# Delta rule stage and expert stage of a two-block decoder: preparing the next group among the products of this one, gram by heads, and a second expert layer by tokens

## The chip, the cores and the metric

The kernel runs on one core of one Trainium2 chip. The metric is the time of one execution on the device, in microseconds (us). TensorE (PE) multiplies matrices; its loads of the stationary operand are shown apart, as PEld. VectorE (DVE), ScalarE (ACT) and GpSimd (POOL) do the elementwise work, and SyncE (SP) starts the transfers.

## What is computed

x is 8 sequences of 256 tokens of 128 channels, in fp32. Block 0 is self-attention with LoRA and rotary positions, cross-attention and an int8-quantised linear layer, each followed by a residual and a layer norm. Block 1 is a gated delta-rule layer, causal cross-attention and a layer of 16 experts. The change is in the first and the last of block 1:

```python
# delta-rule layer: 4 heads of 32 channels
q = silu(causal_conv4(x @ Wq)); k = silu(causal_conv4(x @ Wk)); v = silu(causal_conv4(x @ Wv))
beta = sigmoid(x @ Wb)
q, k = l2norm(q), l2norm(k);  vb = v * beta;  kb = k * beta
# by chunks of tokens: A = -(kb @ k.T) below the diagonal, T = inverse of (I - A)
u = T @ vb;  w = T @ kb
# along the chunks: u_i = u_i - w_i @ S;  o_i = q_i @ S + (q_i @ k_i.T, lower) @ u_i;  S += k_i.T @ u_i
short = fir5(v);  long = fir64(v)         # depthwise, causal
o = gate-weighted sum of short, long, o and v, then RMS norm and Wo
...
# experts: two of 16 for a token, weights cw (zero for the others)
logits = x @ Wg + bg + bias;  cw = softmax of the two largest
h_e = relu(x @ W1_e + b1_e)               # 128 to 256
out = sum over e of cw_e * (h_e @ W2_e + b2_e)   # 256 to 128
x = layernorm(x + out)
```

## The kernel before

The 2048 tokens are worked on in four groups (G = 4) of two sequences, which is 512 tokens or four tiles of 128 (NT = 4). PE writes to four banks or pairs of banks of PSUM: bkA, bkB, bkC and bkD. Each engine runs a queue that is written out by hand, and semaphores order the queues among each other.

The first part runs self-attention, cross-attention and the linear layer in a pipeline of steps (step_pe and its like). Its last steps hold only the tail: the quantised product (L762 turns the quantised rows), the normalisation (L944 to L975), and a turn of the result back to channels (L702). At the end VectorE multiplies the conv weights out (L1375).

The delta stage follows, one group after another (delta_pe, delta_act, delta_pool, delta_dve, delta_sp). For one group:

- Preparation. PE computes conv and projection together, 16 products in bkB (L254), and the logits of beta (L259). ACT takes exp (L458) and silu into qkv (L460). PE turns the values to channels (L264), ACT copies them into vTp (L462), PE does the short FIR, 20 products in bkD (L271). SP writes the values out (L445). POOL squares q and k (L496), VectorE sums them (L520), ACT takes the root (L464), VectorE refines it in a Newton step and scales (L522 to L533), POOL multiplies beta into v and k (L499, L501).
- Gram. PE turns keys (L277, into bkC), scaled keys and queries (L283, into bkA). VectorE spreads the keys over four tiles kz that are zero outside one head (L546), ACT copies the rest to kT (L467), PE multiplies (L291, bkB), VectorE masks each tile into MT (L549).
- Inverse. Diagonal blocks of 32 are copied out (L471, L555), VectorE makes the first factors (L559, L561, L564), POOL masks the levels (L505, L507). Four levels follow. In each, PE makes 128 small products X (banks bkC, bkD) and 128 small products Y (bkB), both at L300; ACT copies X into Xs (L475), and VectorE subtracts Y and turns the result (L569, L571). All work on 32x32 blocks, in two halves of the heads. Then T is copied into full tiles (L481 and its like on VectorE), and PE makes G from it (L324, bkB).
- Z. Four rounds of products (L337, bkA) with a subtraction by VectorE after each but the last (L584).
- State. PE's products L343 to L364 with VectorE's steps (L588 to L597) carry the state over the chunks and write d_tm.

The long FIR (L399) ends this part. The second part holds the gate of the delta layer, cross-attention, and the experts (experts_pe). There 64 turns run, 16 experts for each of 4 groups. In each, up_pe makes the first layer (L2005), ACT adds the bias and applies ReLU (L2119), spread_pe spreads the expert's share over all partitions (L2013), VectorE multiplies the hidden layer by it (L2075), and down_pe adds up the second layer with channels on the partitions (L2025). After a group's last expert the sum is copied and turned back to tokens.

Of the kernel before, what the change touches and what calls it, by code (L numbers as in the profile page):

```python
# [7 lines left out]
BF16 = mybir.dt.bfloat16  # L8
# [79 lines left out]
def decoder(nc, A, out):  # L88

    ctx = ExitStack()  # L90
    with ctx:
# [25 lines left out]
        lora = sb("lora", [8, NLORA])  # L117
# [10 lines left out]
        def row(name):  # L128
# [73 lines left out]
        qkn = sb("qkn", [P, NT, 2 * NH, DV], life=first)  # L202
        vkb = sb("vkb", [P, NT, 2, NH, DV], life=first)
        vb, kb = vkb[:, :, 0], vkb[:, :, 1]
        kT = sb("kT", [P, NT, 2 * P], life=first)
        kz = sb("kz", [P, 2, NH, P], life=first)
# [12 lines left out]
        zb = qkv[:, :, 0:2 * P].rearrange("p t (a h d) -> p t a h d", a=2, h=NH)  # L219

        uz = sq[:, :, :, :].rearrange("p t (a h) d -> p t a h d", a=2)
# [7 lines left out]
        PER.update({"D.z": 1, "D.qkv": 1, "D.ez": 1, "D.silu": 1, "D.beta": 2, "D.sq": 1, "D.ss": 1,  # L229
                    "D.qkn": 1, "D.vkb": 2, "D.tr": NT + 1, "D.trc": NT, "D.kz": NT * NH,  # L230
                    "D.gram": NT, "D.msk": NT, "D.cm": LEVELS - 1, "D.lt": 1, "D.mmX": 2 * NU * (LEVELS - 1), "D.tc": 2 * LEVELS + 2,
                    "D.tcT": 2 * (LEVELS - 1), "D.expA": 8, "D.expD": 8, "D.xs": 2 * (LEVELS - 1),
                    "D.mmY": 2 * NU * (LEVELS - 1), "D.g": NT, "D.mmZ": 2 * NU, "D.zz": 2 * (NU - 1) + 1, "D.uz": 3,
                    "D.state": 3, "D.Sbd": 1, "D.o": 2, "D.oc": 2,
                    "D.vT": 1, "D.vTc": 1, "D.sh": 1, "D.shc": 1, "D.root": 1, "D.r0": 1, "D.newton": 4})
# [8 lines left out]

        def delta_pe(pe, k, i):
            xTp = XT[:, k * GB:(k + 1) * GB, :]
            pe.wait_ge(sem("T.free"), LAST_OF_FIRST)
            if k:
                pe.wait_ge(*at("D.oc", Now(k - 1), 2))
                pe.wait_ge(*at("D.uz", Now(k - 1), 3))  # L250
            for t in range(NT):
                for j in range(TAPS):
                    c = j + (t % 2) * P
                    mm = nc.tensor.matmul(bkB[:, t // 2, t % 2, 0:3 * P], xTp[:, t // 2, c:c + P], conv_bc[:, j, :],  # L254
                                          start=j == 0, stop=j == TAPS - 1)
            mm.then_inc(sem("D.qkv"), 1)
            for t in range(NT):
                c = TAPS - 1 + (t % 2) * P
                mm = nc.tensor.matmul(bkD[:, t * NH:(t + 1) * NH], xTp[:, t // 2, c:c + P], dw("Wb"), start=True, stop=True)  # L259
            mm.then_inc(sem("D.z"), 1)  # L260

            pe.wait_ge(*at("D.silu", i, 1))
            for t in range(NT):
                mm = nc.tensor.transpose(bkC[:, t * P:(t + 1) * P], qkv[:, t, 2 * P:3 * P], ident)  # L264
            mm.then_inc(sem("D.vT"), 1)

            pe.wait_ge(*at("D.vTc", i, 1))
            for t in range(NT):
                for j in range(SHORT):
                    c = j + (t % 2) * P  # L270
                    mm = nc.tensor.matmul(bkD[:, t * P:(t + 1) * P], vTp[:, t // 2, c:c + P], dw("short")[:, j * P:(j + 1) * P],  # L271
                                          start=j == 0, stop=j == SHORT - 1)
            mm.then_inc(sem("D.sh"), 1)
            pe.wait_ge(*at("D.qkn", i, 1))
            pe.wait_ge(*at("D.vkb", i, 2))
            for t in range(NT):
                mm = nc.tensor.transpose(bkC[:, t * P:(t + 1) * P], qkn[:, t, NH:2 * NH, :].rearrange("q h d -> q (h d)"), ident)  # L277
            mm.then_inc(sem("D.tr"), 1)
            for t in range(NT):
                if t >= 2:  # L280
                    pe.wait_ge(*at("D.trc", i, t - 1))
                for n, a in enumerate((kb[:, t, :, :], qkn[:, t, 0:NH, :])):
                    mm = nc.tensor.transpose(bkA[:, t % 2, n * P:(n + 1) * P], a.rearrange("q h d -> q (h d)"), ident)  # L283
                mm.then_inc(sem("D.tr"), 1)
            for t in range(NT):
                pe.wait_ge(*at("D.trc", i, t + 1))
                pe.wait_ge(*at("D.kz", i, NH * (t + 1)))
                if t >= 2:
                    pe.wait_ge(*at("D.msk", i, t - 1))
                for h in range(NH):  # L290
# [4 lines left out]
            def block_products(bank, left, right, done):  # L295

                for m in range(NT * NH // 2):
                    for n in range(NU):
                        r = slice(BLK * n, BLK * (n + 1))
                        mm = nc.tensor.matmul(bank[r, m, :], left[r, m, :], right[r, m, :], start=True, stop=True, skip_group_check=True)  # L300
                        if m == NT * NH // 2 - 1:
# [2062 lines left out]
```

## Time and profile before

| | |
|---|---|
| time, median of 3 runs | 1507.74 us (1497.52 to 1511.58) |
| the profiled execution | 1495.01 us, its span 1493.2 us |
| mean clock granted to PE over the span | 0.833 of full speed |
| PE busy, products | 1083.5 us (73%), 12238 instructions |
| PE busy, weight loads | 684.3 us (46%), 12238 instructions |
| DVE busy | 713.5 us (48%) |
| ACT busy | 526.2 us (35%) |
| POOL busy | 169.5 us (11%) |

The profile shows one execution. A span runs from its first to its last instruction, and a busy time is the sum of what an engine's instructions took. A row of a timeline gives start, duration, engine, line, operation, the tile written and the tiles read, the size of PE's stationary operand, shapes, and the number of instructions drawn together; in brackets stands how long the engine was idle before it and what ended that. "issue" there means that nothing the profile shows was waited for. The full clock of PE is 2.4 GHz, and the half 1.2 GHz.

### The profile page before, as it was taken

The numbers are of one execution on the slowest core, as the hardware profiler recorded it, in microseconds if no ns is written. First come the engines' busy times: TensorE is split into PE (matmuls) and PEld (weight loads), VectorE is DVE, ScalarE is ACT, GpSimd is POOL, SyncE is SP. The second block draws the span as 40 slices with busy tenths as digits, with TensorE's granted clock in tenths as the row PEclk, the third lists the DMA queues.
The fourth block names the chain that finished last, engine by engine and source line by source line (L and its number), as shares of the span: only waits on it lengthen the run. The fifth ranks groups of instructions, "written<-read, shape, count | busy, mean of one in ns | idle before, by whom it ended". The sixth has DMA issues, their size and how long they took to land. (4 is left out here: it accounts for less than half of the span.)

```text
span 1493.2 us, 28452 instructions
## 1 busy us (share of the span) xinstructions
PE 1083.5 (73%) x12238; PEld 684.3 (46%) x12238; DVE 713.5 (48%) x1703; ACT 526.2 (35%) x786; POOL 169.5 (11%) x130
## 2 busy tenths in 40 slices
PE   4787777777375965966867465345687799999997
PEld 2455544443254855756657333123455543333332
DVE  2457667886843142152142226654467744334243
ACT  1355666656221021021211122322365553333332
POOL 1111111100212030030030111211011000000000
PEclk9999999998695885776877756556699989999999
DMA  5523232220030000000030310611132000000000
GB/s 153 106 65 65 59 68 60 60 44 2 7 120 4 8 15 4 7 15 3 22 51 2 103 32 29 139 44 22 32 67 65 2 1 0 1 7 7 0 8 7
DMA packets 42304, 56.30 MB, mean 38 GB/s; under 512 B 3386, under 2 KB 38971, under 8 KB 39363
## 3 DMA queue, kind: packets, MB, share of 16 engines
q1 hardware_dynamic: 42178, 54.48, 15.7%
q8 instruction: 97, 1.59, 0.4%
q14 instruction: 29, 0.23, 0.1%
HBM read 39.79 MB, written 14.68 MB: 36 GB/s over the span
## 5 line engine op out<-in xcount | busy, mean ns | idle before, releaser
L869 DVE TENSOR_REDUCE mx<-bkA 128x4 f32<-128x512 f32 (+1 forms) x192 | 200.5, 1044 | 125.4 <-PE bkA L798 89.0
L1029 ACT ACTIVATE wide<-bkB 128x1024 f32<-128x1024 f32 x192 | 163.0, 880 | 102.6 <-PE bkB L835 70.9
L2119 ACT ACTIVATE pair<-bkB,MW 128x512 f32<-128x512 f32 x128 | 86.8, 687 | 166.9 <-PE bkB L2005 139.1
L2075 DVE TENSOR_TENSOR pair<-pair,bkA 128x1024 f32<-128x1024 f32 x64 | 77.6, 1219 | 126.7 <-PE bkA L2013 126.7
L2005 PE MATMUL bkB<-XT,MW 128*128 128x512 f32 x256 | 126.8, 617 | 0.0
L2025 PE MATMUL bkC<-pair,MW 128*128 128x512 f32 x256 | 121.4, 597 | 5.9 <-DVE pair L2075 5.9
L2025 PEld LDWEIGHTS bkC<-pair,MW 128*128 128x128 f32 x256 | 46.5, 189 | 64.6 <-issue 44.0
L822 PE MATMUL bkB<-nmT,sel 64*128 64x256 bf16 (+1 forms) x768 | 73.1, 270 | 0.3 <-ACT nmT L1021 0.3
L2005 PEld LDWEIGHTS bkB<-XT,MW 128*128 128x128 f32 x256 | 43.2, 188 | 45.8 <-issue 45.8
L790 PE MATMUL bkA<-ops 48*128 48x256 bf16 (+1 forms) x384 | 38.2, 282 | 32.0 <-DVE mx L869 26.8
L702 PE MATMUL bkD<-W,wide 128*128 128x128 f32 x16 | 4.5, 434 | 74.1 <-DVE wide L1604 74.1
L300 PE MATMUL bkB<-Xs,TcT 32*32 32x32 f32 x2048 | 35.3, 237 | 28.8 <-issue 28.8
L569 DVE TENSOR_TENSOR Tc<-Tc,bkB 128x256 f32<-128x256 f32 x32 | 13.5, 421 | 89.1 <-PE bkB L300 89.1
L254 PE MATMUL bkB<-conv_bc,XT 128*128 128x384 f32 x128 | 51.0, 565 | 2.5 <-issue 1.7
L790 PE MATMUL bkA<-pair 48*128 48x256 bf16 (+1 forms) x384 | 35.6, 265 | 22.6 <-DVE mx L869 19.5
L1082 POOL TENSOR_TENSOR ops<-ops,ups 128x512 f32<-128x512 f32 x22 | 25.5, 1157 | 212.5 <-ACT ups L1052 212.5
L856 PE MATMUL bkC<-wide,ops 128*32 128x256 f32 (+1 forms) x768 | 49.2, 378 | 0.0
L856 PE MATMUL bkC<-wide,pair 128*32 128x256 f32 (+1 forms) x768 | 48.6, 374 | 0.1
L300 PEld LDWEIGHTS bkB<-Xs,TcT 32*32 32x32 f32 x2048 | 31.6, 150 | 31.0 <-issue 31.0
L337 PE MATMUL bkA<-qkv,pair 128*128 128x64 f32 x384 | 43.5, 275 | 0.0
L337 PEld LDWEIGHTS bkA<-qkv,pair 128*128 128x128 f32 x384 | 43.2, 192 | 0.0
L720 PE MATMUL bkD<-XT,W 128*128 128x512 f32 x48 | 36.4, 850 | 7.3 <-DVE ups L905 5.9
(328 smaller groups left out, 2025.0 us busy)
## 6 DMA issues: line engine op xcount, KB each, us to landing
stack_scratch<-ups SPq DMA_DIRECT2D x24, 384.0 KB, 2.5
ops<-stack_scratch SPq DMA_DIRECT2D x84, 64.0 KB
pair<-stack_scratch SPq DMA_DIRECT2D x84, 64.0 KB
ops<-in_taps SPq DMA_DIRECT2D x2, 2048.0 KB, 11.2
MW<-in_MW SPq DMA_DIRECT2D x4, 1024.0 KB, 17.3
ops<-stack_scratch SPq DMA_DIRECT2D x12, 192.0 KB
pair<-stack_scratch SPq DMA_DIRECT2D x12, 192.0 KB
W<-in_W SPq DMA_DIRECT2D x1, 2179.0 KB, 8.8
```

Of the source, the lines that this page charges most:

```text
L254: mm = nc.tensor.matmul(bkB[:, t // 2, t % 2, 0:3 * P], xTp[:, t // 2, c:c + P], conv_bc[:, j, :], start=j == 0, stop=j == TAPS - 1)
L300: mm = nc.tensor.matmul(bank[r, m, :], left[r, m, :], right[r, m, :], start=True, stop=True, skip_group_check=True)
L337: mm = nc.tensor.matmul(Z_bank[:, t, :, h, :], (LT if n + 1 < NU else TTf)[:, m, :], (zb if n else vkb)[:, t, :, h, :], start=True, stop=True)
L790: mm = nc.tensor.matmul(o[a][:, hh, :], stk[r, 0, 2 * u + hh, c0:c0 + P], stk[r, 1, 2 * u + hh, b * S:b * S + kw], start=hh == 0, stop=not ...
L822: nc.tensor.matmul(o[a][:, hh, :], sel16[r, 2 * u + hh, :], nmT[r, :, :].rearrange("c t q -> c (t q)")[:, q0:S], start=hh == 0, stop=False ...
L856: mm = nc.tensor.matmul(bkC[32 * c:32 * c + 32, uu * S + q0:(uu + 1) * S], vaug2[s % 2][:, 2 * b + kt, a * HG + 2 * u + hh, :], pT[:, n % ...
L869: nc.vector.tensor_reduce(mx[:, b, qt, :, 2 * u:2 * u + 2], bkA[:, :, 0:2 * kw].rearrange("q a (h k) -> q a h k", h=2), AX.X, ALU.max).the ...
L1029: nc.scalar.activation(pT[:, n % 2, kt, :, 0:wd], bkB[:, kt, :, 0:wd], ACT.Exp, scale=SCALE).then_inc(sem("A.exp"), 1)
L2005: nc.tensor.matmul(bank_b(bkB[:, n % 2, f, :]), MW[:, c:c + P], x_of(STEPS2 + g), start=True, stop=True).then_inc(sem("M.up"), 1)
L2025: mm = nc.tensor.matmul(bkC[:, :], MW[:, c:c + P], hT[:, n % 2, f, :], start=False, stop=e == NE - 1 and f == HID - 1, skip_group_check=True)
L2075: nc.vector.tensor_tensor(hT[:, n % 2, :, :], hr[:, n % 2, :, :], bkA[:, n % 2, :].rearrange("p (o t) -> p o t", o=1).to_broadcast([P, HID ...
L2119: nc.scalar.activation(hr[:, n % 2, f, :], bkB[:, n % 2, f, :], ACT.Relu, bias=mw("eb1")[:, 2 * (n % NE) + f:2 * (n % NE) + f + 1]).then_i ...
```

## The change

In the delta stage the preparation of group g + 1 is cut up and placed among the products of group g. Four of its conv products go behind the grams, twelve go one by one behind the halves of the first three levels, the logits of beta behind the third level, the value transposes behind the first round of Z, and the short FIR behind the second and the third. The other engines get their parts at the matching places of their queues. Group 0's preparation goes into the last two steps of the first part. Two sets of qkn and vkb take turns. The gram is one product for each tile and head, from 32 rows of one tile kq that holds keys, scaled keys and queries, and the spread keys kz are gone. Masks, diagonal copies and first factors run in two halves, and so do the copies of T. Banks are shared out anew.

In the experts the second layer is multiplied with the tokens on the partitions: four token tiles times two halves of the hidden layer, each with a stationary operand of its own. VectorE adds it, weighted by the token's share, to a sum in SBUF that begins with the residual and the weighted biases. Spreading the shares, their split into three bf16 parts and the turn back at a group's end are gone.

```diff
 def delta_pe(pe, g, i):
+    pe.wait_ge(*at("D.shc", i, 1))
     pe.wait_ge(*at("D.qkn", i, 1))
     pe.wait_ge(*at("D.vkb", i, 2))
...
     for t in range(NT):
+        for n, a in enumerate((qkn[:, t, NH:2 * NH, :], vkb[:, t, 1, :, :], qkn[:, t, 0:NH, :])):
+            mm = nc.tensor.transpose(turn_to(t)[:, n * P:(n + 1) * P], a.rearrange("q h d -> q (h d)"), ident)
...
         for h in range(NH):
-            mm = nc.tensor.matmul(bkB[:, t % 2, h // 2, h % 2 * 2 * P:(h % 2 + 1) * 2 * P], kz[:, t % 2, h, :], kT[:, t, :],
-                                  start=True, stop=True)
-        mm.then_inc(sem("D.gram"), 1)
+            r = quadrant(h)
+            nc.tensor.matmul(gram_bank(t, h)[:, t % 2 * 2 * P:(t % 2 + 1) * 2 * P], kq[r, t, 0:P], kq[r, t, P:3 * P],
+                             start=True, stop=True, skip_group_check=True).then_inc(sem("D.gram"), 1)
...
+    follows = g + 1 < G
+    if follows:
+        for n in range(4):
+            conv_pe(pe, g + 1, n)
     for l in range(1, LEVELS):
         for a in range(2):
...
             block_products(X_bank(a), Cl[:, l - 1, half(a), :], Tc[:, half(a), :], sem("D.mmX"))
+            if follows and l < TAPS:
+                conv_pe(pe, g + 1, 4 * l + a)
         for a in range(2):
...
             block_products(Y_bank(a), TcT[:, half(a), :], Xs[:, half(a), :], sem("D.mmY"))
+            if follows and l < TAPS:
+                conv_pe(pe, g + 1, 4 * l + a + 2)
+        if follows and l == TAPS - 1:
+            betas_pe(pe, g + 1)
...
+    if follows:
+        pe.wait_ge(*at("D.silu", Now(g + 1), 1))
     for n in range(NU):
...
+        if g + 1 < G and n == 0:
+            values_turn_pe(pe, g + 1)
+        if g + 1 < G and n in (1, 2):
+            short_pe(pe, g + 1, 2 * n - 2)
+            short_pe(pe, g + 1, 2 * n - 1)
...
 def delta_act(act, g, i):
...
+    if g + 1 < G:
+        betas_act(act, g + 1)
...
+    if g + 1 < G:
+        silu_act(act, g + 1)
     for t in (2, 3):
         act.wait_ge(*at("D.g", i, t + 1))
...
+    if g + 1 < G:
+        values_turn_act(act, g + 1)
+        root_act(act, g + 1)
...
 def delta_dve(dve, g, i):
...
+        if g + 1 < G and n == 0:
+            squares_dve(dve, g + 1)
+        if g + 1 < G and n == 1:
+            normal_dve(dve, g + 1)
+    if g + 1 < G:
+        short_dve(dve, g + 1)
...
 @block.tensor
 for s in range(STEPS2 + 3):
     step_pe(pe, s)
+    if s == STEPS2:
+        for n in range(NT * TAPS):
+            conv_pe(pe, 0, n)
+        betas_pe(pe, 0)
+    if s == STEPS2 + 1:
+        values_turn_pe(pe, 0)
+        for t in range(NT):
+            short_pe(pe, 0, t)
...
 @block.scalar
 for s in range(STEPS2 + 3):
     step_act(act, s)
+    if s == STEPS2:
+        betas_act(act, 0)
+        silu_act(act, 0)
+        root_act(act, 0)
+    if s == STEPS2 + 1:
+        values_turn_act(act, 0)
...
 def down_pe(pe, n):
-    pe.wait_ge(sem("M.h"), n + 1)
-    for f in range(HID):
-        mm = nc.tensor.matmul(bkC[:, :], MW[:, c:c + P], hT[:, n % 2, f, :], start=False, ...)
+    pe.wait_ge(sem("M.relu"), 2 * n + 2)
+    if n >= 2:
+        pe.wait_ge(sem("M.acc"), NT * (n - 1))
+    for t in range(NT):
+        for f in range(HID):
+            c = MAT["W2"][0] + (e * HID + f) * P
+            mm = nc.tensor.matmul(bkA[:, n % 2, t * P:(t + 1) * P], hr[:, n % 2, f, t * P:(t + 1) * P], MW[:, c:c + P],
+                                  start=f == 0, stop=f == HID - 1, skip_group_check=True)
     mm.then_inc(sem("M.dn"), 1)
...
 def weighted_dve(dve, n):
-    nc.vector.tensor_tensor(hT[:, n % 2, :, :], hr[:, n % 2, :, :], bkA[:, n % 2, :] ..., ALU.mult).then_inc(sem("M.h"), 1)
+    for t in range(NT):
+        nc.vector.scalar_tensor_tensor(out=acc[:, g % 2, t, :], in0=bkA[:, n % 2, t * P:(t + 1) * P], scalar=cw[:, g, t, e:e + 1],
+                                       in1=acc[:, g % 2, t, :], op0=ALU.mult, op1=ALU.add).then_inc(sem("M.acc"), 1)
...
 def relu_act(act, n):
-            act.wait_ge(sem("M.h"), n - 1)
+            act.wait_ge(sem("M.dn"), n - 1)
```

## Rows read from the trace of the kernel before

**Rows 1.** Windows by stage: us, busy (count) PE/PEld/DVE/ACT/POOL, PE clock, DMA share, GB/s.

```profile
409.00:826.30 417.30, 296.54 (x5432) 257.84 (x5432) 134.39 (x272) 68.13 (x120) 58.03 (x33) 0.74 0.08 23
...
1210.50:1484.30 273.80, 267.28 (x671) 104.04 (x664) 102.29 (x205) 96.98 (x147) 0.00 (x0) 1.00 0.01 3
```

**Rows 2.** Timeline, hand-over from group 0 to group 1's key transposes.

```profile
511.67 12.62 PE L254 MATMUL bkB<-conv_bc,XT 128*128 128x384 f32 x32 [0.56 <-issue]
...
529.56 1.89 POOL L496 TENSOR_TENSOR sq<-qkv 128x1024 f32<-128x1024 f32 x1 [72.28 <-ACT qkv L460]
...
531.26 7.13 PE L271 MATMUL bkD<-DW,vTp 128*128 128x128 f32 x40 [0.68 <-ACT vTp L462]
...
538.22 0.60 PE L277 MATMUL bkC<-W,qkn 128*128 128x128 f32 x4
```

**Rows 3.** Timeline, all engines, group 1, from the masks to the T copies.

```profile
549.47 1.23 DVE L549 TENSOR_TENSOR wide<-bkB,DW 128x1024 f32<-128x1024 f32 x1 [1.02 <-PE bkB L291]
...
552.02 0.69 DVE L559 TENSOR_TENSOR Xs<-Bc,DW 128x512 f32<-128x512 f32 x1 [0.42 <-ACT Bc L471]
552.74 1.63 DVE L561 TENSOR_TENSOR TcT<-DW,Xs 128x512 f32<-128x512 f32 x1
...
555.00 1.07 PE L300 MATMUL bkC<-Tc,Cl 32*32 32x32 f32 x64 [5.58 <-DVE Tc L564]
...
558.80 1.51 PE L300 MATMUL bkB<-Xs,TcT 32*32 32x32 f32 x97 [1.45 <-issue]
...
585.12 1.26 ACT L481 COPY pair<-TcT 32x512 f32<-32x512 f32 x2 [4.79 <-DVE TcT L571]
```

**Rows 4.** Page, parts 3 and 5 (queue: packets, MB; groups: busy, mean ns).

```profile
q8 instruction: 97, 1.59, 0.4%
...
L2025 PEld LDWEIGHTS bkC<-pair,MW 128*128 128x128 f32 x256 | 46.5, 189 | 64.6 <-issue 44.0
```

**Rows 5.** Windows inside group 1: conv, block products, G, Z, state step.

```profile
511.60:524.30 12.70, 12.63 (x35) 7.38 (x35) 0.00 (x0) 0.00 (x0) 0.00 (x0) 0.83 0.08 23
555.00:585.00 30.00, 15.81 (x1024) 14.79 (x1024) 6.83 (x17) 2.98 (x8) 7.42 (x4) 0.50 0.02 4
587.70:592.80 5.10, 5.09 (x32) 5.09 (x33) 1.38 (x2) 0.58 (x1) 0.00 (x0) 0.68 0.02 3
592.80:607.50 14.70, 14.51 (x131) 14.37 (x129) 4.13 (x6) 1.32 (x3) 0.00 (x0) 1.00 0.00 1
607.90:618.90 11.00, 10.39 (x46) 9.96 (x46) 1.27 (x3) 0.41 (x2) 0.00 (x0) 0.50 0.00 0
```

**Rows 6.** Timeline of PE, end of the first part and group 0.

```profile
395.02 0.61 PE L762 MATMUL bkD<-ident,xq 128*128 128x128 bf16 x4 [7.46 <-DVE xq L995]
...
408.96 1.63 PE L254 MATMUL bkB<-conv_bc,XT 128*128 128x384 f32 x2 [0.77 <-DVE conv_bc L1375]
...
433.10 0.60 PE L277 MATMUL bkC<-W,qkn 128*128 128x128 f32 x4
```

**Rows 7.** Timeline of PE, one expert.

```profile
1312.73 0.59 PE L2025 MATMUL bkC<-pair,MW 128*128 128x512 f32 x1
...
1313.57 1.99 PE L2005 MATMUL bkB<-XT,MW 128*128 128x512 f32 x4
1315.39 1.88 PE L2025 MATMUL bkC<-pair,MW 128*128 128x512 f32 x4
...
1317.52 1.99 PE L2005 MATMUL bkB<-XT,MW 128*128 128x512 f32 x4
```

**Rows 8.** Timeline of PE, runs with a new stationary tile in each pass.

```profile
199.35 1.16 PE L730 MATMUL bkD<-W,cT_all 128*128 128x128 f32 x8
...
596.43 10.88 PE L337 MATMUL bkA<-qkv,pair 128*128 128x64 f32 x96
```

**Rows 9.** Timeline of PE's weight loads, start of the long FIR.

```profile
830.92 1.32 PEld L399 LDWEIGHTS bkB<-ops,ups 128*32 128x32 f32 x64 [0.20 <-issue]
```

**Rows 10.** Timeline of VectorE, end of the FFN of the first block.

```profile
400.90 1.12 DVE L1001 SCALAR_TENSOR_TENSOR ups<-bkD,xs,W 128x128 f32<-128x128 f32 x4
```

More of the change, by code:

```diff
@@ new lines, in betas_pe, with values_turn_pe @@
+        def betas_pe(pe, g):
+            for t in range(NT):
+                c = TAPS - 1 + (t % 2) * P
+                mm = nc.tensor.matmul(bkA[:, 0, 3 * P + t * NH:3 * P + (t + 1) * NH], XT[:, g * GB + t // 2, c:c + P], dw("Wb"),
+                                      start=True, stop=True, skip_group_check=True)
+            mm.then_inc(sem("D.z"), 1)
+        def values_turn_pe(pe, g):
+            pe.wait_ge(*at("D.silu", Now(g), 2))
+            if g:
+                pe.wait_ge(*at("D.xs", Now(g - 1), 2 * (LEVELS - 1)))
+            else:
+                pe.wait_ge(sem("A.ov"), CORE["ov"] * STEPS2)
+            for t in range(NT):
+                mm = nc.tensor.transpose(bkC[:, t * P:(t + 1) * P], qkv[:, t, 2 * P:3 * P], ident)
+            mm.then_inc(sem("D.vT"), 1)
@@ new lines, in short_pe @@
+        def short_pe(pe, g, t):
+            if t == 0:
+                pe.wait_ge(*at("D.vTc", Now(g), 1))
+                pe.wait_ge(*at("D.ez", Now(g), 1))
+            for j in range(SHORT):
+                c = j + (t % 2) * P
+                mm = nc.tensor.matmul(short_bank(g)[:, t * P:(t + 1) * P], vTp[:, t // 2, c:c + P], dw("short")[:, j * P:(j + 1) * P],
+                                      start=j == 0, stop=j == SHORT - 1)
+            if t == NT - 1:
+                mm.then_inc(sem("D.sh"), 1)
@@ new lines, in betas_act, with silu_act @@
+        def betas_act(act, g):
+            i = Now(g)
+            act.wait_ge(*at("D.z", i, 1))
+            nc.scalar.activation(ez, bkA[:, 0, 3 * P:3 * P + NT * NH], ACT.Exp, scale=-1.0).then_inc(sem("D.ez"), 1)
+        def silu_act(act, g):
+            i = Now(g)
+            act.wait_ge(*at("D.qkv", i, 1))
+            if g:
+                act.wait_ge(sem("v_out"), 16 * g)
+                act.wait_ge(*at("D.vkb", Now(g - 1), 1))
+                act.wait_ge(*at("D.qkn", Now(g - 1), 1))
+            for n, bank in ((1, bkA[:, :, :]), (0, bkB[:, 1, :, :])):
+                nc.scalar.activation(qkv[:, 2 * n:2 * n + 2, :], bank[:, :, 0:3 * P], ACT.Silu).then_inc(sem("D.silu"), 1)
@@ new lines, in delta_act @@
+        def delta_act(act, g, i):
+            for t in (0, 2):
+                act.wait_ge(*at("D.tr", i, t + 1))
+                nc.scalar.copy(kq[:, t, :], turn_to(t)[:, 0:3 * P]).then_inc(sem("D.trA"), 1)
+            for a in range(2):
+                act.wait_ge(*at("D.msk", i, 5 if a else 2))
+                for n in (0, 1):
+                    r = quadrant(n)
+                    nc.scalar.copy(Bc[r, half(a), :], MT[r, 2 * a:2 * a + 2, :, r].rearrange("p t h c -> p (t h) c")).then_inc(sem("D.expA"), 1)
@@ L1859, in shares_pe @@
             for t in range(NT):
-                mm = nc.tensor.transpose(bkD[0:NE, t * P:(t + 1) * P], cw[:, t, :], ident)
-            mm.then_inc(sem("T.full"), 1)
-        def share_parts_pe(pe, s):
-            spare_bank(pe, "cp", s)
-            pe.wait_ge(*at("M.rt", Now(group(s)), 24))
-            for t in range(NT):
-                mm = nc.tensor.transpose(bkD16[0:3 * NE, t * P:(t + 1) * P], cp[:, t, :, :].rearrange("q j e -> q (j e)"), ident16[:, :])
+                mm = nc.tensor.transpose(bkD[0:NE, t * P:(t + 1) * P], cw[:, group(s), t, :], ident)
             mm.then_inc(sem("T.full"), 1)
@@ L2027, in down_pe @@
             mm.then_inc(sem("M.dn"), 1)
-        def out_pe(pe, g):
-            pe.wait_ge(sem("M.oT"), g + 1)
-            turn_pe(pe, ("eT", g), [oT[:, t * P:(t + 1) * P] for t in range(NT)])
         def experts_pe(pe):
```

630 lines of the change are left out of this document (307 added, 323 removed).

## The prediction

> **What bounds the kernel now.** I read the views in this order. First the windows by stage: the delta stage takes 417.3 us with TensorE (PE) busy 296.54 of them, the expert stage 273.8 with PE busy 267.28 [rows 1]. The change touches these two and hardly the others. Then the timeline of one group of the delta stage: group 1's conv products start at 511.67, 0.56 after the last products of group 0 ("issue", no engine was waited for), and its key transposes at 538.22. These 26.5 us are a chain of one engine at a time: conv (12.62), betas, silu, value transposes, squares beside the short FIR (1.89, 7.13), norms [rows 2]. Then the block products: from 555.00 to 585.12, 30 us, at the half clock, PE busy 15.81 [rows 3, 5]. What ends its idle time there is no other engine: the rows say "issue", 1.45 us before a run of 97. The instruction queue of PE moved 1.59 MB in 97 packets [rows 4], for 24476 instructions (12238 products and as many weight loads): 252 to a packet, 126 pairs. PE stops about every 127 pairs, so it waits there for its own instructions. Before the first stop 159 products ran in this group (64, 64, 31), more than one packet, so one packet lies ahead. PE runs through a packet in about 2.0 us (126 at 1.51/97), and the next came 1.45 after that, 3.4 us after PE stepped into the last one: a stop is what the run leaves over of the transfer. Last the expert timeline: one expert every 3.95 us (1317.52 - 1313.57), PE always occupied: four passes of 512 columns up, four down, and the spread in what is left [rows 7]. (Each fp32 product shows as two passes.)
>
> The sum is made against the profiled execution, 1495.0 us (span 1493.2 and 1.8 around it). It is the fastest of the four times shown; their mean is 1503, the median of the three runs 1507.7. I take the sum off 1503.
>
> **The change, part by part.**
> Preparation of groups 1 to 3. The chain of 26.5 us leaves the hand-over [rows 2]: 3 x 26.5 = 79.5 us off. Its work goes to three places.
>
> The conv products: 4 of 16 go behind the grams, where PE waits for the masks (free); 12 go between block products, 24 passes a group. The conv run took 12.62 for 32 passes, 0.394 each [rows 2]: 9.5 us. They change the tile shape from 32x32 to 128x128 and back, 24 times; at a change of shape the loads of the long FIR show 0.20 idle [rows 9]: 4.8 us. The cover is the idle time of PE in the block products, 30.0 - 15.81 = 14.2, three of four levels of it: 10.6. A slower packet leaves less to wait for, so most fits; 14.3 - 10.6 = 3.7 is left, and I take 5 for imperfect fit. Bounds: 0 if all of it fits, and 20 if no stop shrinks and the clock stays at its half (a mean clock of 0.83 over the conv run [rows 5] is a third of the time at half: 0.33 a pass at full clock, 0.66 at half; 24 x 0.66 = 15.8, plus 4.8). Three groups: +15, from 0 to +60.
>
> Silu, exp and the root are queued on ScalarE (ACT) behind the last Xs copies, behind the T copies and behind the LT copies. Silu waits for nothing late; behind it queue the LT copies of tiles 2 and 3, which wait for G products of about 5 us anyway [rows 5]. PE waits for silu before Z (bank bkA), also not late. GpSimd's squares and scaling, VectorE's reduction and Newton steps lie between Z steps, beside some 20 us of PE, Z with 14.7 [rows 5] and the 5.0 below. At nothing, covered by the Z products; from the squares to the transposes they took 538.22 - 529.56 = 8.7 [rows 2], and uncovered they would cost that a group. First the row: the identity subtraction L561 took 1.63 while GpSimd's L505 ran, its like L559, which began before it, 0.69 [rows 3]. The Trainium skill, page "SBUF — State Buffer", section "SBUF: two separate sides", has this as a rule: a VectorE operation with both inputs in SBUF and a GpSimd operation that reads SBUF exclude each other for a whole instruction. By it the norms moved beside GpSimd could each be held up once, up to the 1.89 of the squares; by the rows they lie under the Z products, and the sum is the same unless that cover goes.
>
> The value transposes and the short FIR go between Z steps, which keep PE full [rows 5]: 40 passes at the Z pace, 10.88/96 = 0.113 us [rows 8], are 4.5, with the four transposes 5.0 a group: +15; at the pace of [rows 2], 7.13 and 0.60 for four transposes, it is +23.
>
> Values go out on SyncE's queue (SP) after silu, ahead of the delta write; nothing waits late for it.
>
> Gram by heads. From the first transpose to the first block product it took 555.00 - 538.22 = 16.8. Now: turning and copying about 3, grams 1, masks for as many elements as before 4 x 1.23 = 4.9, and diagonal copies and first factors, which took 555.00 - 550.70 = 4.3 [rows 3] and come now in halves; with waits 14. The second half decides, since Y of half 0 stands behind X of half 1 in PE's order. The rows hold no four-fold row tiling of 256 columns; if heads run one after another, it costs 3 more. So -2.8 a group, four groups: -11, between 0 and -24. T copies by halves let G start before the second half is copied: -2 of the 2.6 between 585.12 and 587.7, four groups -8, between 0 and -12.
>
> Preparation of group 0 moves into the end of the first part. There PE stood idle for 7.46 us before 395.02, since 387.6 [rows 6]. Conv, 12.6 us, fills more than this hole: it ends at about 400.2, betas 401.2; the squares start 17.9 after conv does [rows 2], at 405.5, end at 407.4, and with the reduction the root stands at about 410. Until then the last group's quantised product (L762), its copy on ACT behind silu and root, and the norm on VectorE behind the squares are all queued: they start 15 us late. They took 13.9 us to the first conv (395.02 to 408.96); now some of the norms lie among them, 2.5 as an estimate (from the root, some 3.5 us after 529.56, to 538.22 they took 5, part of it GpSimd's). The first key transpose comes at about 426.5 instead of 433.10: -6.5, between 0 and -12.
>
> Delta in all: -79.5 + 15 + 15 - 11 - 8 - 6.5 = -75.
>
> Experts. The up passes stay: 4 x 0.43 = 1.72 (a single 512-column pass shows 0.59, four in a row 1.88, so three steps are 1.29 and the tail after the last step 0.16). The spread goes with its change-overs, 3.95 - 8 x 0.43 = 0.51 [rows 7]. Down becomes 16 passes of 128 columns, each with its own weights: streaming alone 0.107; the rows with a new stationary tile in each pass give 0.113 at 64 columns and, less the tail, (1.16 - 0.16)/8 = 0.125 at 128 [rows 8]. I take 0.113: 1.81. With 0.1 of change-over the expert takes 3.63: -0.32, times 64 = -21. Bounds: 0.107 with nothing (3.43, -33) and 0.125 with 0.2 (3.92, -2). VectorE's four weighted sums are 0.28 each, 1.12 [rows 10] beside 3.63 of PE, so they stay hidden; ReLU on ACT waits for down products two experts back, as it waited for VectorE. The turning back of each group and the share parts go: -4.
>
> Sum: -75 - 21 - 4 = -100, so 1503 - 100 = 1403, from the profiled time 1395; I say 1400. All ends added: 1350 to 1505.
>
> **The rivals.**
> A: the stops don't shrink, because a packet is asked for only when PE has run out. Then conv and switches come on top, 14.3 to 20 a group instead of 5: +36, 1436. For it: the stops are nearly alike. Against it: 159 products ran before the first one.
> B: conv keeps PE full among the block products, and the clock, which stood at half there while PE was half idle, and was full in Z with PE occupied [rows 5], rises. Then the excess is 0 (-15), G runs at 0.113 a pass instead of 5.1 us for 32 (-1.5 x 4) and the state step, 11.0 at the half clock, takes some 4 less in one group: -25, 1375.
> C, slower: the weight loads of the down passes are not covered. Each pass then costs its stream and its load as recorded, 0.107 + 0.189 [rows 4], 0.183 above the 0.113: 1024 passes x 0.183 = +187, 1587. It turns the change into a loss from a pace of 0.113 + 100/1024 = 0.21 us a pass. Against it: 0.113 and 0.125 in the rows with a load for each pass [rows 8]. The Trainium skill, page "TensorE: Matmul & The Clock Gate", section "Part 3: Packing small matmuls — row/col tiling", says that weight loads overlap matmuls in flight only where the row groups differ, and here they are the same 128 rows. By that rule C would be the case; the Z rows, also on 128 rows, do not bear it out.
> D: the preparation doesn't hide: its chain after conv, 538.22 - 524.3 = 14 us [rows 2], ends after the state step. It would give back 10 in three groups: 1430. It has 33 us from the T copies on, so hardly.
>
> **How the numbers follow.** Forecast 0.48, A 0.22, B 0.22, C 0.04, D 0.04. The range takes in A, B and D with their spread: 1355 to 1450; C and the worst ends are left out. One per cent, 15 us, is about what this measurement can tell from no change. Below 1493 (1507.7 less 15) lie the forecast, A, B and D almost wholly: 0.93 faster, 0.03 within, 0.04 slower.
>
> **What would show it.** After: no run of conv between two groups' d_tm; key transposes within 1 us of it; groups of about 85 us (from group 0's key transposes to group 1's it was 538.22 - 433.10 = 105 [rows 2, 6]); block products still stopping at "issue" but for less; Z with short FIR about 20 us; 3.6 us an expert. I am wrong if conv lengthens the block products by more than 10 us a group, if PE idles in Z for silu or norms, if L762's successor comes after 412, or if down passes stand 0.2 us apart.

## The result, and the profile after

The changed kernel takes 1372.64 us (median of 5 runs, 1361.42 to 1377.93) beside 1501.66 for the kernel before on the same chip (1490.28 to 1511.58): a ratio of 0.9128, 95% interval 0.9057 to 0.9198. I had said 1400, from 1355 to 1450. The gain is 129 us where the sum had 100.

The page of the changed kernel, parts 1 and 3:

```profile
span 1370.9 us, 30098 instructions
...
PE 1024.3 (75%) x12934; PEld 718.3 (52%) x12934; DVE 696.3 (51%) x1858; ACT 519.0 (38%) x798; POOL 169.6 (12%) x134
...
q8 instruction: 103, 1.69, 0.5%
```

PE has 696 passes more and is busy 59 us less. (The rows count passes, two for each fp32 product and one for a transpose: the 64 small products of a row are 32 products of the kernel, and the 128 X and 128 Y of a level are 64 and 64.) The windows say where the 122.3 us of span went (columns as in [rows 1]; from the first block product to G in groups 0 to 3, Z of groups 0 and 1, the stretch between delta stage and experts, the experts):

```profile
436.79:474.37 37.58, 25.80 (x1056) 17.02 (x1057) 12.14 (x28) 8.18 (x20) 9.29 (x5) 0.82 0.16 51
519.03:553.54 34.51, 25.17 (x1057) 16.75 (x1057) 12.14 (x28) 8.18 (x20) 9.29 (x5) 0.85 0.01 4
598.93:632.75 33.82, 24.62 (x1056) 16.26 (x1057) 12.08 (x28) 7.31 (x18) 9.29 (x5) 0.89 0.02 4
675.78:709.85 34.07, 15.86 (x1024) 14.71 (x1025) 12.13 (x28) 6.71 (x18) 9.28 (x5) 0.51 0.11 17
479.85:499.10 19.25, 19.25 (x174) 19.12 (x172) 8.19 (x14) 3.36 (x5) 1.73 (x2) 1.00 0.01 2
558.70:577.90 19.20, 19.20 (x174) 19.12 (x172) 8.19 (x14) 3.36 (x5) 2.05 (x2) 1.00 0.00 1
737.04:1120.65 383.61, 234.71 (x2549) 148.92 (x2549) 204.34 (x517) 148.38 (x216) 52.94 (x37) 0.70 0.23 52
1120.65:1362.90 242.25, 237.81 (x1376) 172.35 (x1372) 94.61 (x386) 88.50 (x142) 0.00 (x0) 0.99 0.01 4
```

The experts lost 31.5 us (273.74 in the same cut before), the stretch ahead of them 0.7, the end 0.9. The other 89 went in the delta stage and group 0's preparation. Read the first four lines against each other: group 3 has no next group and so no conv among its products, and it takes as long as groups 1 and 2, which carry twelve conv products each. With conv PE is busy 25 us instead of 16, in the same time, and the granted clock is 0.82 to 0.89 instead of 0.51.

PE's timeline at the hand-overs (group 0's first key transposes, group 1's, group 2's, and the start of the long FIR):

```profile
428.38 0.87 PE L458 MATMUL bkA<-W,ups 128*128 128x128 f32 x6 [0.68 <-ACT XT L1144]
...
506.84 1.75 PE L556 MATMUL bkC<-o_tm,wide 128*128 128x32 f32 x8
509.12 0.47 PE L458 MATMUL bkA<-W,qkn 128*128 128x128 f32 x1 [0.52 <-DVE y L701]
...
588.28 1.54 PE L458 MATMUL bkA<-W,ups 128*128 128x128 f32 x6 [0.52 <-DVE y L701]
...
737.04 2.68 PE L273 MATMUL bkB<-ops,ups 128*32 128x64 f32 x128 [0.52 <-DVE y L701]
```

Nothing stands between two groups but the 0.52 us in which VectorE writes d_tm out. From group to group it takes 80.7, 79.2 and 77.5 us (the third group's transposes begin at 665.75), then 71.3 to the long FIR; before it was 105.1, 108.9, 103.0 and 76.3. [rows 2, 6] hold the first of these.

PE's timeline of one expert, as in [rows 7]:

```profile
1202.44 1.88 PE L2107 MATMUL bkB<-XT,MW 128*128 128x512 f32 x4
1204.16 1.95 PE L2125 MATMUL bkA<-MW,pair 128*128 128x128 f32 x16
1205.94 1.88 PE L2107 MATMUL bkB<-XT,MW 128*128 128x512 f32 x4
```

One expert every 3.50 us: 1.72 for the first layer, 1.78 for the sixteen passes of the second, 0.111 a pass. Each of them has a weight load, recorded at 0.193 us in the mean (L2125, 1024 loads), and none of it shows in the pace.

### The profile page after: what moved, and what is told of

It reads as the page before. It is cut to its first block and busy times, and to the rows that moved or that the text cites. A ratio compares the mean times of both kernels' runs of the same rounds, so it can differ in the third digit from the quotient of the medians.

```text
span 1370.9 us, 30098 instructions
## 1 busy us (share of the span) xinstructions
PE 1024.3 (75%) x12934; PEld 718.3 (52%) x12934; DVE 696.3 (51%) x1858; ACT 519.0 (38%) x798; POOL 169.6 (12%) x134
## 5 line engine op out<-in xcount | busy, mean ns | idle before, releaser
L2215 ACT ACTIVATE pair<-bkB,MW 128x512 f32<-128x512 f32 x128 | 81.1, 684 | 149.6 <-PE bkA L2125 148.2
L2125 PEld LDWEIGHTS bkA<-MW,pair 128*128 128x128 f32 x1024 | 124.4, 193 | 25.1 <-issue 24.1
L2174 DVE SCALAR_TENSOR_TENSOR pair<-bkA,cw,pair 128x128 f32<-128x128 f32 x256 | 72.1, 345 | 125.9 <-PE bkA L2125 125.9
L2125 PE MATMUL bkA<-MW,pair 128*128 128x128 f32 x1024 | 126.0, 276 | 0.0
L2107 PE MATMUL bkB<-XT,MW 128*128 128x512 f32 x256 | 120.5, 593 | 0.0
L892 PE MATMUL bkA<-ops 48*128 48x256 bf16 (+1 forms) x384 | 38.7, 285 | 31.3 <-DVE mx L971 25.5
L1187 POOL TENSOR_TENSOR ops<-ops,ups 128x512 f32<-128x512 f32 x22 | 25.5, 1158 | 214.9 <-ACT ups L1157 214.9
L522 PE MATMUL bkA<-W,pair 128*128 128x64 f32 x384 | 44.0, 274 | 0.0
L522 PEld LDWEIGHTS bkA<-W,pair 128*128 128x128 f32 x384 | 43.7, 192 | 0.0
L804 PEld LDWEIGHTS bkD<-W,wide 128*128 128x128 f32 x16 | 2.9, 217 | 77.5 <-DVE wide L1728 77.5
L474 PE MATMUL bkB<-Xs,TcT 32*32 32x32 f32 x2048 | 30.6, 214 | 16.2 <-issue 16.2
L474 PEld LDWEIGHTS bkB<-Xs,TcT 32*32 32x32 f32 x2048 | 26.4, 126 | 30.5 <-issue 29.4
```

The costliest lines, as they stand in the source:

```text
L522: mm = nc.tensor.matmul(Z_bank[:, t, :, h, :], (LT if n + 1 < NU else TTf)[:, m, :], (zb if n else vkb)[:, t, :, h, :], start=True, stop=True)
L892: mm = nc.tensor.matmul(o[a][:, hh, :], stk[r, 0, 2 * u + hh, c0:c0 + P], stk[r, 1, 2 * u + hh, b * S:b * S + kw], start=hh == 0, stop=not ...
L2107: nc.tensor.matmul(bank_b(bkB[:, n % 2, f, :]), MW[:, c:c + P], x_of(STEPS2 + g), start=True, stop=True).then_inc(sem("M.up"), 1)
L2125: mm = nc.tensor.matmul(bkA[:, n % 2, t * P:(t + 1) * P], hr[:, n % 2, f, t * P:(t + 1) * P], MW[:, c:c + P], start=f == 0, stop=f == HID ...
L2174: nc.vector.scalar_tensor_tensor(out=acc[:, g % 2, t, :], in0=bkA[:, n % 2, t * P:(t + 1) * P], scalar=cw[:, g, t, e:e + 1], in1=acc[:, g ...
L2215: nc.scalar.activation(hr[:, n % 2, f, :], bkB[:, n % 2, f, :], ACT.Relu, bias=mw("eb1")[:, 2 * (n % NE) + f:2 * (n % NE) + f + 1]).then_i ...
```

## The experiments

All ratios are to the kernel before, run on the same chip. Levels are counted from the first block product to the end of the last. For the noise of one trace: in the five kernels here whose delta stage is the same (the changed one, the one with the experts of before, the two with another tail and the one with the spread put back), the delta stage, from group 0's first transposes to the long FIR, takes 306.0 to 313.8 us, 308.7 in the changed one, and the mean of the levels of groups 0 to 2 is 32.7 to 33.2.

**The two parts alone.** The kernel before with the expert part only, and the changed kernel with the experts of before.

> The kernel before with the expert part of the change alone. Theory (the gain of the experts is the spread with its change-overs, and the second layer by tokens runs at the pace of a pass with its load covered): one expert every 3.51 us instead of 3.95, 64 times -28, and about -5 for the turn back and the share parts, so some 33 under the kernel before, about 1468 us; delta stage as before, with 105, 109 and 103 us from group to group. Rival (the parts lean on each other, and what the rest of the kernel lost comes from the delta part): only the 25 of the prediction's sum, about 1476, or an expert at another pace than 3.51.

> The changed kernel with the experts of the kernel before. Theory (the two parts of the change do not lean on each other): the delta part alone gives what the whole gives less the experts' part, 1502 - 129 + 31, about 1400 us. Rival (they do): more than 10 us off.

Experts alone: 0.9702 (0.9621 to 0.9783), 45 us with an interval of 32 to 57. Delta part alone: 0.9426 (0.9374 to 0.9479), 86 us. Multiplied they make 0.9145, the whole has 0.9128: the ratios show no leaning on each other. The 1416.55 us of the delta part are 16 from the 1400 that I expected, beyond the 10 I had left, so by its own words this expectation missed. I had taken the experts' 31 from two medians, and by ratio the whole less the experts leaves 0.943, which is what it shows. The rows put the excess outside the delta stage: the profiled execution is 45.9 us longer than that of the changed kernel, with 3.7 ahead of group 0's transposes, 1.8 in the delta stage and 40.4 behind it. There the code is that of the kernel before, which takes 33.0 us more than the changed one behind its delta stage, so 7.4 of the 45.9 came with no change of code. One expert takes 3.50 us in the first of these kernels, as in the changed one; the 33 that I expected and the 31.5 of the rows lie at the lower bound of its interval, 32.

**Conv in one run.** All twelve conv products behind the third level:

```diff
-                    if follows and l < TAPS:
-                        conv_pe(pe, g + 1, 4 * l + a)
...
                 if follows and l == TAPS - 1:
+                    for n in range(4, NT * TAPS):
+                        conv_pe(pe, g + 1, n)
                     betas_pe(pe, g + 1)
```

> The changed kernel, with the twelve conv products of the next group in one run behind the third level instead of one by one behind the halves. Theory F (the levels are bound by PE's own instructions, one packet of 126 pairs about every 3.85 us, and conv fills the stops): the levels go back to the half clock, their stops to 1.5 to 1.9 us, and the conv run comes on top with 24 passes of 0.42 to 0.66, 8 to 14 us a group in three groups, partly eaten by the packets that come meanwhile (one packet, about 2 us): +18 to +36 us, 1390 to 1410. Rival A (the stops do not depend on what PE does meanwhile): where conv stands makes no difference, within 5 us of the changed kernel.

1395.80 us, 0.9298 (0.9243 to 0.9353): 25 us of the gain are lost. PE's timeline around the run in group 0, and the window of the three levels ahead of it:

```profile
458.78 1.67 PE L474 MATMUL bkB<-Xs,TcT 32*32 32x32 f32 x106
462.27 0.53 PE L474 MATMUL bkB<-Xs,TcT 32*32 32x32 f32 x19 [1.83 <-issue]
462.73 5.49 PE L337 MATMUL bkB<-conv_bc,XT 128*128 128x384 f32 x8
468.01 5.49 PE L337 MATMUL bkA<-conv_bc,XT 128*128 128x384 f32 x16
473.34 0.95 PE L345 MATMUL bkA<-DW,XT 128*128 128x4 f32 x8
...
436.86:462.30 25.44, 11.47 (x753) 10.59 (x753) 8.27 (x17) 3.04 (x8) 9.28 (x5) 0.58 0.23 73
```

The granted clock is 0.58 over the first three levels, and the conv run then takes 10.6 us, 9.2 and 9.1 in groups 1 and 2. Most of that is added: these levels are 10.0, 4.7 and 8.0 us longer than group 3's in the same kernel, where those of the changed kernel are 3.6, 0.4 and -0.2 longer (table below). The levels account for 19.5 of the 25 us. Where the products stand decides; rival A falls.

**Conv twice.** The same places as in the changed kernel, each of the twelve issued twice:

```diff
+            for k in range(times):
+                mm = nc.tensor.matmul(conv_bank(t)[:, 0:3 * P], XT[...], conv_bc[:, j, :],
+                                      start=j == 0, stop=j == TAPS - 1 and k == times - 1, ...)
```

> The changed kernel, with each of the twelve conv products between the block products issued twice (taps 1 to 3 then count double). Theory F (conv fills stops): 24 passes more a group, 10 us at 0.42, against stops left of 4 to 6.5 us: half is hidden, +4 to +6 a group, +12 to +18 in all, stops down to 1 to 3 us a group. Rival (what made conv free is the clock that rose once, which now stays full): the passes cost their 0.42 each, +10 a group, +30 in all.

0.9194 (0.9136 to 0.9253): about 10 us above the changed kernel, but the intervals overlap. The levels say it more sharply:

| levels, us (stops at "issue", us) | group 0 | group 1 | group 2 | group 3 |
|---|---|---|---|---|
| kernel before | 28.9 (12.8) | 29.1 (13.3) | 27.2 (11.4) | 29.2 (13.3) |
| changed kernel | 35.2 (6.5) | 32.0 (4.0) | 31.4 (3.9) | 31.6 (12.2) |
| conv in one run | 41.8 (11.7) | 36.5 (8.8) | 39.8 (11.0) | 31.8 (12.4) |
| conv twice | 34.0 (1.8) | 33.9 (0) | 34.1 (1.9) | 30.3 (11.6) |
| X products of a half twice | 38.1 (7.6) | 38.3 (7.9) | 36.3 (7.5) | 35.7 (14.3) |

The changed kernel enters its levels with the factors of one half, and waits 2.9 to 3.6 us in the first of them for the other half; so its group 3 takes longer than before although it carries no conv. Twenty-four passes more a group change the levels by -1.2, 1.9 and 2.6 us, 1.1 in the mean, less than the 4 to 6 I had said, and far from the 10 of the rival. One stop of 1.8 or 1.9 is left in groups 0 and 2 and none in group 1, where PE has its full clock all through:

```profile
514.75:548.67 33.92, 29.77 (x1080) 19.51 (x1080) 10.01 (x21) 6.55 (x16) 9.29 (x5) 1.00 0.02 4
```

**More small products.** The 64 X passes of the first half issued twice in each level (`block_products(..., times=2 - a)`).

> The changed kernel, with the 64 X products of the first half issued twice in each level (same operands, same result): 256 more pairs a group, 1024 in all. Theory F (a packet of 126 pairs every 3.85 us): 2.03 packets more a group, +7.8 each, +31 in all, about 1404 us, in groups with conv and without alike. Rival C (the rate of PE itself bounds the levels, by its clock): 256 pairs at 0.011 to 0.0165 us, +2.8 to +4.2 a group, +11 to +17 in all, and less in the groups with conv, where the clock is higher.

0.9314 (0.9242 to 0.9385), 28 us above the changed kernel with an interval of about 15 to either side, which takes in both expectations. The levels grow by 2.9, 6.3, 4.9 and 4.0 us: 18.0 in all. That is neither the 31 of a fixed 3.85 us a packet nor the 11 to 17 of PE's pace alone. The stops grew in each group, 10.7 us in all, which PE's pace alone would not do; and the packets came faster than I had fixed them at: in group 3 its 1280 pairs take 3.5 us for each 126, before 3.9. Part of that may come from the first level, where 128 passes instead of 64 precede the wait for VectorE, so that a packet can come during this wait. The size stays open.

**The transfers themselves.** No edit: the view of DMA traffic, 30 us of block products in forty slices of 0.75 us, where only instructions are moved (the 11 belongs to another engine's). First the kernel before (group 3), then the changed kernel (group 1), then conv twice (group 1):

```profile
GB/s 0 0 0 22 0 0 0 0 22 0 0 0 0 22 0 0 0 0 22 0 0 0 0 22 0 0 0 0 0 22 0 0 0 0 22 11 0 0 0 0
...
q8 instruction: 7, 0.11, 1.7%
```

```profile
GB/s 0 0 22 0 0 0 0 0 22 0 0 0 0 22 0 0 0 0 22 0 0 0 0 22 0 0 0 22 0 0 0 0 22 0 0 0 0 0 0 0
...
q8 instruction: 7, 0.11, 1.5%
```

```profile
GB/s 0 0 0 22 0 0 0 0 0 22 0 0 0 0 22 0 0 0 0 0 22 0 0 0 0 0 22 0 0 0 0 22 0 0 0 0 22 0 0 0
...
q8 instruction: 7, 0.11, 1.6%
```

Each 22 is one packet of instructions. From the first to the seventh it is 31 slices in the kernel before, 3.9 us a packet, and 30 in the changed one, 3.75, although PE does half as much again between them. Where conv is doubled it is 33, 4.1 us: there PE is the slower of the two. That is theory F seen directly, and it is why work placed between the small products is nearly free. The packet itself is short: in slices of 0.1 us the second of the first line lies in the one from 773.2 to 773.3. PE's stop ends at 775.67, 2.4 us later; at the seven stops of this group it is 2.3 to 2.8.

**The rest of the preparation at the hand-over.** Value transposes, short FIR, sum of squares, root, norms and short copy go behind the state step on their engines:

```diff
+            if g + 1 < G:                       # end of delta_pe
+                pe.wait_ge(*at("D.oc", i, 2))
+                pe.wait_ge(*at("D.uz", i, 3))
+                values_turn_pe(pe, g + 1)
+                for t in range(NT):
+                    short_pe(pe, g + 1, t)
```

> The changed kernel, with conv, betas, silu and squares of the next group where they are, but value transposes, short FIR, the sum of the squares, root, norms and the short copy behind the state step, as a chain at the hand-over. Theory (what lies between the Z products is hidden there but for PE's own 4.5 us): Z goes from 19.2 back to 14.7, and a chain of 9 to 10 us comes between the last write of the state and the key transposes: +4 to +6 a group, +12 to +18 in all, 1385 to 1391 us. Rival (the preparation between the Z products costs more than it hides, since VectorE and GpSimd hold each other up there): within 3 us of the changed kernel, or faster.

1382.76 us, 0.9216 (0.9160 to 0.9273): 13 us above the changed kernel, as expected, though the intervals overlap. The rows bear it out: the delta stage takes 319.7 us, 11.0 more than in the changed kernel and 5.9 more than the longest of the five named above. The timeline of group 0's hand-over there:

```profile
504.53 1.12 PE L356 MATMUL bkC<-W,qkv 128*128 128x128 f32 x4 [0.52 <-DVE y L694]
...
506.32 6.70 PE L365 MATMUL bkD<-DW,vTp 128*128 128x128 f32 x40 [0.68 <-ACT vTp L389]
...
513.97 0.30 PE L458 MATMUL bkA<-W,qkn 128*128 128x128 f32 x1 [0.94 <-issue]
```

Nine and a half microseconds stand between the groups, against 4.8 by which Z gets shorter. So norms between the Z products do not hold PE up: in the changed kernel it is busy 19.20 of Z's 19.20 us in group 1.

**The spread put back.** One product of its size behind the second layer in 48 experts, read by nobody:

```diff
                 down_pe(pe, n)
+                if n >= NE:
+                    nc.tensor.matmul(bkD[:, :], ident16[0:48, :], pick_m[0:48, ...], start=True, stop=True)
```

> The changed kernel, with one product more in each of the last 48 experts, of the size of the old spread (48x128 stationary, 512 columns, bf16), behind the second layer; nobody reads it. Theory (the gain of an expert is the spread with its change-overs, 0.51 us): +0.4 to +0.5 an expert, +19 to +24 in all. Rival (only the 0.21 of its columns count, and the rest of the gain comes from the second layer): +10.

0.9333 (0.9268 to 0.9398), 31 us above the changed kernel, with some 15 to either side. PE's timeline:

```profile
1334.77 0.39 PE L2157 MATMUL bkD<-pick_m,ident 48*128 48x512 bf16 x1
1335.09 1.99 PE L2107 MATMUL bkB<-XT,MW 128*128 128x512 f32 x4
...
1338.79 0.39 PE L2157 MATMUL bkD<-pick_m,ident 48*128 48x512 bf16 x1
```

One expert takes 4.02 us, 0.52 more, 25 in 48, where I had 19 to 24. One product recorded at 0.39 us costs 0.52, change-overs and all. The second layer by tokens gives nothing of its own; with the spread back an expert takes 0.07 more than before (3.50 + 0.52 - 3.95). The gain is the spread that it makes needless.

**The zero fills, and the tail of the first part.** Group 0's transposes came at 428.38, not at 426.5. All engines, at the last norm of the first part in the changed kernel:

```profile
421.09 1.05 POOL L406 TENSOR_TENSOR ups<-ups,o_tm 128x512 f32<-128x512 f32 x1 [8.98 <-DVE ups L435]
421.13 1.02 DVE L1070 SCALAR_TENSOR_TENSOR ra<-var,r 128x4 f32<-128x4 f32 x1
422.07 1.80 POOL L1446 MEMSET pair<- 128x2048 f32 x1
422.19 0.16 DVE L1072 TENSOR_TENSOR rb<-ra,r 128x4 f32<-128x4 f32 x1
422.38 3.26 DVE L1074 TENSOR_SCALAR ra<-rb 128x4 f32<-128x4 f32 x1
423.81 1.80 POOL L1447 MEMSET pair<- 128x2048 f32 x1
```

The first kernel moves the two fills ahead of the squares; the second also orders PE, ScalarE and VectorE there by need:

```diff
             for s in range(STEPS2 + 2):
                 step_pool(pool, s)
-            squares_pool(pool, 0)
...
             nc.gpsimd.memset(TTf[:, :, :], 0.0).then_inc(s_memset, 1)
             nc.gpsimd.memset(Tf[:, :, :], 0.0).then_inc(s_memset, 1)
+            squares_pool(pool, 0)
```

> The changed kernel, with GpSimd's two zero fills of the full T tiles ahead of group 0's squares instead of behind its scaled keys. In the changed kernel three small VectorE operations of the last norm took 1.02, 3.26 and 0.17 us beside these fills, against 0.16 to 0.19 elsewhere. Theory (a VectorE operation is held up by a GpSimd operation beside it): the operations go back to 0.2 and group 0's first key transposes come 3 to 4 us earlier, 424.5 instead of 428.4; the whole is 3 to 4 us shorter, less than the runs can tell, and the trace shows it. Rival (they wait for something else): they stay at 1 and 3 us.

> As the last, and group 0's preparation ordered by need: eight conv products, then the turn of the last quantised rows, then the other eight; ScalarE copies the turned rows ahead of exp and silu; VectorE does the last linear layer's output ahead of the sum of the squares. Theory (the last norm of the first part, and not the preparation, is the chain that group 0 waits for: PE idled 7.2 us for the copy behind silu and root): key transposes at about 420, 8 us earlier than in the changed kernel, the whole 8 us shorter. Rival (the preparation of group 0 is as late as the norm): no more than with the zero fills moved.

With the fills moved, L1074 takes 0.17 us; L1070, again beside L406, still takes 1.02, where I had expected 0.2. Counted from the start of conv, the norm ends 2.8 us earlier, and the transposes come 1.0 earlier, where I had said 3 to 4. I had missed what is late next: PE's last turn now stands behind the short FIR.

```profile
419.66 7.12 PE L365 MATMUL bkA<-DW,vTp 128*128 128x128 f32 x40 [0.68 <-ACT vTp L389]
426.61 0.60 PE L804 MATMUL bkD<-W,xall 128*128 128x128 f32 x4
427.89 0.87 PE L458 MATMUL bkA<-W,ups 128*128 128x128 f32 x6 [0.68 <-ACT XT L1144]
```

The time with the fills moved is 0.9121 (0.9062 to 0.9181), and with the tail ordered 0.9093 (0.9039 to 0.9147); neither is to be told from 0.9128. The gain of the ordered tail, 6.7 us where I had said 8, is in the rows of the next kernel, which has the same tail: 29.2 us from the turn ahead of conv to the transposes (394.86 to 424.09), 35.9 before (392.47 to 428.38).

**Filling the stops.** Since the levels can hide 10 us more, value transposes and short FIR go there too, with silu, in banks that conv leaves:

```diff
+                if l == 1:
+                    conv_pe(pe, g + 1, 4 + 2 * a)
+                    conv_pe(pe, g + 1, 5 + 2 * a)
+                if l == 2:
+                    conv_pe(pe, g + 1, 12 + a)
+                if l == 4 and a == 1:
+                    values_turn_pe(pe, g + 1)
+                if l == 4 and a == 2:
+                    short_pe(pe, g + 1, 0)
+                if l == 4 and a == 3:
+                    for t in range(1, NT):
+                        short_pe(pe, g + 1, t)
```

> As the kernel with the ordered tail, and in the delta stage the rest of PE's preparation moved from Z into the block products: two conv products behind each half of the first level, one behind each of the second, silu in the third, value transposes and short FIR among the fourth level, in banks that conv leaves. Theory F (the levels hide some 10 us of PE's work a group until their stops are gone): Z goes from 19.2 back to 14.7, the levels grow by 1 to 2 us, so -2.5 to -3.5 a group, -8 to -10 against the ordered tail, about 1352 to 1358 us. Rival (silu and the value copy on ScalarE hold up the Xs copies, on which the products wait): the levels grow by 4 us or more, and nothing is won.

1358.40 us, 0.9051 (0.9017 to 0.9085), the lowest ratio of all; its interval still touches that of the changed kernel and overlaps that of the ordered tail. In the rows the delta stage takes 303.4 us (424.09 to 727.48) instead of 308.7, so 5.3 of the 8 to 10 expected. It is only 2.6 below the shortest of the five named above, so this gain is likely and not shown. Group 1's levels, its Z, and one stop:

```profile
508.18:542.73 34.55, 26.55 (x1071) 19.75 (x1071) 10.01 (x21) 10.24 (x20) 9.29 (x5) 0.85 0.05 12
549.68:564.50 14.82, 14.60 (x130) 14.34 (x128) 7.29 (x13) 2.78 (x4) 1.05 (x1) 1.00 0.00 1
```

```profile
536.89 0.43 PE L474 MATMUL bkD<-Tc,Cl 32*32 32x32 f32 x14 [2.36 <-issue]
537.25 1.11 PE L355 MATMUL bkB<-W,qkv 128*128 128x128 f32 x4
```

Z is back at 14.8. But the levels grew by 0.1, 2.5 and 4.9 us, and 0.9 to 1.8 are added ahead of G: conv, crowded into the first two levels, leaves the third and the start of the fourth without cover, and the stops there are back at 2.2 and 2.4. In the levels of groups 0 to 2 PE waits for VectorE and at "issue", and never for ScalarE, so the rival is not what the rows show. Work to hide has to be spread over the stops.

## Why the prediction was right

The direction, the places and most of the prices stand. Term by term, from the two profiled executions:

| term | predicted, us | measured, us |
|---|---|---|
| hand-over less what lies in levels and Z, gram and halves, groups 0 to 2 | 3 x -21.3 | -24.4, -29.7, -25.5 |
| the same in group 3 (gram and halves alone) | -4.8 | -5.0 |
| conv among the block products, each group | +5 | +1.3 |
| value transposes and short FIR in Z, each group | +5.0 | +4.8 |
| group 0's preparation | -6.5 | -4.7 |
| one expert | -0.32 | -0.45 |
| share parts, turns and other | -4 | -4 |

The first line is the change from one group's transposes to the next group's, with everything in it; the conv and Z lines are two of its parts. Measured, conv is the mean of the levels of groups 0 to 2 less those of group 3, 32.9 - 31.6 (if each group is set against itself in the kernel before, and group 3's growth taken off, it is 2.0), and the work in Z is 19.2 less group 3's 14.4. Of the 22 us that the rows have beyond the sum of 100, conv is 3 x 3.7 = 11 and the experts 64 x 0.13 = 8.

**The term that was mis-sized** is conv among the block products: "14.3 - 10.6 = 3.7 is left, and I take 5 for imperfect fit". It cost 1.3. The mechanism fits the views as I put it: one packet ahead, asked for when PE steps into the last one, so that a stop is what the run leaves over. In group 3 of the kernel before each next packet lies 1.1 to 1.6 us behind the end of a stop, and PE goes on 2.3 to 2.8 us behind the packet. I priced the conv passes at 0.394 us, from a run of mixed clock, and allowed for change-overs of 0.20 each. PE's timeline in the first two levels of group 0 has both paces:

```profile
445.11 1.08 PE L474 MATMUL bkB<-Xs,TcT 32*32 32x32 f32 x64
446.12 1.57 PE L337 MATMUL bkB<-conv_bc,XT 128*128 128x384 f32 x2
447.62 0.75 PE L474 MATMUL bkB<-Xs,TcT 32*32 32x32 f32 x64
448.30 0.91 PE L337 MATMUL bkB<-conv_bc,XT 128*128 128x384 f32 x2
449.15 0.75 PE L474 MATMUL bkC<-Tc,Cl 32*32 32x32 f32 x64
```

Most pairs of conv passes take 0.84 or 0.85 from start to the next start, with both change-overs, and two in each group 1.2 to 1.6: about 11 us a group, where I had 14.3. The small products run 64 in 0.75 us instead of 1.08. Both come with the clock: it is granted at 0.53 from 445.11 to 447.62, about its half, and at 1.00 from there to 450.67, after PE had run without a stop. What is left is about what the instructions themselves cost: an estimate from this trace is 32 passes more (conv and beta logits) of 126 to a packet, at 3.85 us, 1.0 us.

The cheaper conv was the first half of rival B, whose time, 1375, is nearly the one measured; that it came so near is partly luck. Its second half is not borne out: G took 5.2 to 6.5 us, as before (5.1 to 6.6), and the state step took 10.0, 10.4, 7.3 and 7.3 us in groups 0 to 3, where it took 8.3, 12.1, 8.6 and 7.3 before, 1.3 less in all. Instead the experts gave 8 us beyond my sum, which are no part of B.

The clock is not what sets the length of the levels, though: group 3 took 31.6 us at 0.51, conv twice 33.9 at 1.00. By the views of the traffic the packets set it, at 3.75 to 3.9 us each, until PE has more to do than that; only the doubled X products came faster, at 3.5. Rival A fell with the conv in one run, and in the changed kernel the stops do shrink, from 11.4 to 13.3 us a group to 3.9 to 6.5. Rival C: a pass of the second layer takes 0.111 us, on the same 128 rows with its load of 0.193, far from the 0.21 from which it would have been a loss. The Trainium skill, page "TensorE: Matmul & The Clock Gate", section "Part 3: Packing small matmuls — row/col tiling", has loads overlap only between different row groups; this trace does not agree for 128x128 tiles in fp32, at 1024 passes. Rival D did not come: PE never idles in the Z of groups 0 and 1 (busy 19.25 of 19.25 and 19.20 of 19.20 us), and the next transposes follow 0.52 us behind the state step.

**The experts** gave more than foretold, since 16 passes run at 0.111 with no change-over, where I had 0.113 and 0.1.

**Group 0's preparation** came 1.9 us later than said. Of the 15 us that I let the last norm wait it waited 7.2 at ScalarE, behind silu and root:

```profile
413.51 0.58 PE L871 MATMUL bkD<-ffn_w,xqT 128*128 128x128 bf16 x4 [7.18 <-ACT xqT L1144]
```

I had not counted the two zero fills, which held one VectorE operation up for 3.1 us. The Trainium skill, page "SBUF — State Buffer", section "SBUF: two separate sides", fits these rows: an operation with two inputs in SBUF is shut out by a GpSimd operation that reads SBUF (L1070 beside L406), and not by a fill, which reads nothing (L1072, 0.16 us beside L1446), while an operation in a two-port mode is shut out by either; that L1074 ran in that mode no row shows.

## What to carry to other kernels

A stage of many small matrix products can be bound by the fetching of its own instructions: idle time at "issue" at even distances, and one packet on the instruction queue at each. Such a stage took other matrix work almost for nothing here, as long as it was spread evenly and no longer than the stops; in one run behind the third level it cost most of its price. And before an experiment moves a late operation, name what is late next: the zero fills held the norm up by 3 us, and 1 us came of moving them.

## What was not expected of the hardware

A packet of 16 KB of instructions takes one slice of 0.1 us of traffic, but PE goes on only 2.3 to 2.8 us later, and the next comes 3.75 to 3.9 us after the last, until PE itself is slower. Issuing twelve conv products of 384 columns twice lengthened the levels by 1.1 us in the mean, where I had priced them at 10 us of PE's time.
